# Delta-rule scan: state projection in column strips with a new PE order, and pair-product broadcasts as a float32r high part plus remainder

**Trace summary.** How to read it: one execution, slowest core, us unless ns; L and a number is a source line. 1 busy time by engine, 2 the same in 40 slices (tenths; PEclk the granted TensorE clock), 3 DMA queues, 4 the chain that set the end, 5 groups by cost and what they waited for, 6 DMA issues and landing times. The chain is left out here.

```text
span 9359.4 us, 85230 instructions
## 1 busy us (share of the span) xinstructions
PE 7315.6 (78%) x26320; PEld 5018.9 (54%) x26320; DVE 5066.0 (54%) x6686; ACT 2531.8 (27%) x4696; POOL 2123.1 (23%) x2410
## 2 busy tenths in 40 slices
PE   3888588887878788888698899675453988999799
PEld 1766466666666666666454587332222862222487
DVE  3888655555555555555565532247878753333322
ACT  1222222222222222222243311124441223333111
POOL 0555543343334333433211011000000000000011
PEclk6999755555555555555599899886565558888899
DMA  4333412111111211111111100321111221111200
GB/s 141 135 131 134 123 45 57 46 50 46 46 50 48 57 46 50 46 46 48 68 59 63 52 27 31 125 66 34 27 27 24 61 45 37 36 27 28 98 22 31
DMA packets 626848, 545.65 MB, mean 58 GB/s; under 512 B 460721, under 2 KB 537009, under 8 KB 593329
## 3 DMA queue, kind: packets, MB, share of 16 engines
q1 hardware_dynamic: 626528, 541.45, 20.1%
HBM read 380.02 MB, written 161.35 MB: 58 GB/s over the span
## 5 line engine op out<-in xcount | busy, mean ns | idle before, releaser
L885 POOL TENSOR_TENSOR ffn_hid_low<-ffn_hid,ffn_hid_high 128x512 fp32r<-128x512 f32 x128 | 164.6, 1286 | 3564.1 <-ACT ffn_hid_high L875 3564.1
L1305 PEld LDWEIGHTS scan_z_ps<-scan_X,scan_ST 128*128 128x128 f32 x4096 | 901.0, 332 | 25.9 <-issue 14.3
L1305 PE MATMUL scan_z_ps<-scan_X,scan_ST 128*128 128x32 f32 x4096 | 890.1, 396 | 0.0
L297 PE MATMUL proj_acc<-proj_xn,proj_w 128*128 128x512 f32 x3072 | 731.6, 401 | 124.6 <-ACT proj_decay L343 87.7
L2267 PE MATMUL attend_ot<-attend_e,attend_v 128*64 128x512 f32 (+3 forms) x1280 | 681.4, 622 | 91.4 <-ACT attend_e L2294 91.4
L297 PEld LDWEIGHTS proj_acc<-proj_xn,proj_w 128*128 128x128 f32 x3072 | 595.8, 195 | 260.6 <-ACT proj_decay L343 90.6
L1550 DVE TENSOR_TENSOR scan_P<-scan_G,scan_z_ps 128x256 f32<-128x256 f32 x512 | 213.6, 417 | 852.2 <-PE scan_z_ps L1377 380.8
L1290 PE MATMUL scan_bc_ps<-scan_stage,scan_ones 128*128 128x512 f32 x512 | 477.5, 1035 | 193.0 <-ACT scan_Pq L1135 178.1
L1891 PE MATMUL csum_sc<-csum_qk 96*128 96x512 f32 (+3 forms) x640 | 289.2, 568 | 395.3 <-ACT csum_e L1915 350.0
L390 DVE SCALAR_TENSOR_TENSOR proj_y<-proj_raw,proj_cw,proj_y 128x2048 f32<-128x2048 f32 x144 | 575.7, 3998 | 19.1 <-DVE proj_y L386 2.6
L1453 POOL TENSOR_TENSOR scan_stage<-scan_X,scan_k 128x384 f32<-128x384 f32 (+3 forms) x448 | 436.4, 1011 | 626.1 <-ACT scan_k L1135 626.1
(11 more groups left out here) (225 smaller groups left out, 14777.6 us busy)
## 6 DMA issues: line engine op xcount, KB each, us to landing
scan_abar<-decays SPq DMA_DIRECT2D x64, 1024.0 KB, 4.6
csum_qk<-qk SPq DMA_DIRECT2D x96, 256.0 KB
cmax_qk<-qk SPq DMA_DIRECT2D x96, 256.0 KB
attend_qk<-qk SPq DMA_DIRECT2D x96, 256.0 KB
proj_beta_rows<-beta SPq DMA_DIRECT2D x16, 1024.0 KB, 8.1
stream_k<-proj_res SPq DMA_DIRECT2D x16, 1024.0 KB, 3.9
stream_beta_k<-proj_resb SPq DMA_DIRECT2D x16, 1024.0 KB, 3.9
stream_beta_v<-proj_resb SPq DMA_DIRECT2D x16, 1024.0 KB, 3.8
```

The costliest lines, as they stand in the source:

```text
L297: mm = pe.matmul(acc[:, (j * TT + t) % 8, :], w[:, u, wh, j, k, :], xn[:, xh, k, t * TOK:(t + 1) * TOK], start=(p == 0 and k == 0), stop=( ...
L1305: mm = pe.matmul(z_ps[:, u % 2, :, :, h], ST[:, a, g, :], X[:, c, :, :, 4 * e:4 * e + 4, h].rearrange("p w t b -> p (w t) b"), start=(a == ...
```

**Timings so far.**

| what | value |
|---|---|
| median of 3 runs | 9357.21 us (9354.1 to 9375.66) |
| profiled execution: time, span | 9361.14 us, 9359.4 us |
| busy in the span: PE, PEld, DVE, ACT, POOL | 7315.6, 5018.9, 5066.0, 2531.8, 2123.1 us |
| mean granted clock of the span | 0.722 |
| first and last `solve` of the scan phase start at | 1152.1 and 4636.5 us |

**Reference program.**

```
def step(St, inp):
    kt, qt, vt, at, bt = inp
    Sk = jnp.einsum('bhij,bhj->bhi', St, kt)
    err = Sk - vt
    Sn = at[..., None] * St - (bt[..., None] * err)[..., None] * kt[:, :, None, :]
    ot = jnp.einsum('bhij,bhj->bhi', Sn, qt)
    return (Sn, ot)
```

**Modification.** The diff touches `scan_phase` alone. It has five parts.

1. `project_state` swaps its operands. The weights are now the 32 columns of keys and queries of a head, and the 128 columns of that head's state move. The four head groups `g` go to four column strips of the array, 32 columns each (`tile_position=(0, 32 * g)`), and land in 32 partitions each of a new PSUM tile `zt_ps`. The result is transposed against what is needed, so ACT copies it (`turn_z`) and PE turns it back into `z_ps` with four matmuls against the identity (`turn_back`).
2. `spread` is two float32r matmuls in place of one float32 matmul: ACT rounds the staged products to float32r (`round_stage`, tile `high`), POOL subtracts (`remainder`, tile `low`), and PE adds the products of ones with both.
3. PE's `body` is written in another order, and `gram_next` and `gram_block` are cut in pieces; the second piece of `gram_block` comes behind the last `cross` of a block.
4. The three small copies of `evacuate` (steps 0 to 2) move from ACT to DVE; the one of step 3 stays on ACT.
5. ACT's body is reordered, `X` is laid out by block, `kc` holds two pairs and is filled by a separate `relay_k`; in DVE's even block two `scale_state` move ahead of the second `solve`.

```diff
@@ scalar @@
+            def round_stage(it, pu, f):
+                act.wait_ge(staged, NSTAGE * q + (2, 4, 5, 7)[f])
+                reach(act, bc_done, 4 * q + f - 1)
+                reach(act, low_done, 4 * q + f - 1)
+                copy(high[:, f % 2], stage[:, 4 * f:4 * f + 4, :]).then_inc(high_done, 1)
...
+            def turn_z(n):
+                act.wait_ge(zt_done, n + 1)
+                reach(act, pq_done, n)
+                copy(zT[:, :, :], zt_ps[:, :, :]).then_inc(zt_evac, 1)
@@ tensor @@
             def spread(it, pu, f):
-                pe.wait_ge(staged, NSTAGE * q + (2, 4, 5, 7)[f])
+                pe.wait_ge(low_done, 4 * q + f + 1)
...
-                pe.matmul(bc_ps[:, :, :], ones[:, :], stage[:, 4 * f:4 * f + 4, :],
-                          start=True, stop=True).then_inc(bc_done, 1)
+                pe.matmul(bc_ps[:, :, :], ones_r[:, :], high[:, f % 2], start=True, stop=False)
+                pe.matmul(bc_ps[:, :, :], ones_r[:, :], low[:, f % 2], start=False, stop=True).then_inc(bc_done, 1)
...
                     for g in range(NG):
-                        h = GH * g + a
-                        mm = pe.matmul(z_ps[:, u % 2, :, :, h], ST[:, a, g, :],
-                                       X[:, c, :, :, 4 * e:4 * e + 4, h].rearrange("p w t b -> p (w t) b"),
-                                       start=(a == 0 and g == 0), stop=True, skip_group_check=True)
+                        mm = pe.matmul(zt_ps[32 * g:32 * g + 32, a, :],
+                                       X[:, c, e, :, :, :, GH * g + a].rearrange("p w t b -> p (w t b)"),
+                                       ST[:, a, g, :], start=True, stop=True, tile_position=(0, 32 * g))
                 if quarters[-1] == 3:
-                    mm.then_inc(pq_done, 1)
+                    mm.then_inc(zt_done, 1)
+            def turn_back(it, u):
+                pe.wait_ge(zt_evac, n + 1)
+                reach(pe, oz_done, n - 1)
+                for a in range(GH):
+                    mm = pe.matmul(z_ps[:, u % 2, :, :, a::GH].rearrange("p w b g -> p g (w b)"),
+                                   zT[:, a, :], idt[:, :], start=(a == 0), stop=True, skip_group_check=True)
+                mm.then_inc(pq_done, 1)
...
             def body(it, u, left):
+                if e == 0 and not is_first(p):
+                    update_state(p, (0, 1))
                 turn_u(n, e, c, 0)
                 if left >= 1:
-                    gram_next(it, u)
+                    gram_next(it, u, (0,))
                 cross(n, e, z, 0)
                 if e == 0:
                     if not is_first(p):
-                        update_state(p, (0, 1))
...
+                        update_state(p, (2, 3))
+                elif left >= 1:
+                    spread(it, pu + 1, 2)
+                turn_u(n, e, c, 1)
+                if left >= 1:
+                    gram_next(it, u, (1,))
+                cross(n, e, z, 1)
+                if left >= 1:
+                    gram_next(it, u, (2, 3))
+                if e == 0:
+                    if left >= 2:
+                        spread(it, pu + 1, 0)
+                elif left >= 1:
+                    spread(it, pu + 1, 3)
+                turn_u(n, e, c, 2)
+                if e == 0:
+                    project_state(it, u + 1, (0, 1))
+                elif left >= 1:
+                    turn_k(p, pu)
+                cross(n, e, z, 2)
+                if left >= 1:
+                    project_state(it, u + 1, (2, 3) if e == 0 else range(4))
+                    turn_u(n, e, c, 3)
+                    if e == 0 and left >= 2:
+                        spread(it, pu + 1, 1)
+                    turn_back(it, u + 1)
+                    gram_block(it, u + 1, 0)
                     cross(n, e, z, 3)
+                    gram_block(it, u + 1, 1)
@@ gpsimd @@
+            def remainder(it, pu, f):
+                pool.wait_ge(high_done, 4 * q + f + 1)
+                reach(pool, bc_done, 4 * q + f - 1)
+                pool.tensor_tensor(low[:, f % 2], stage[:, 4 * f:4 * f + 4, :], high[:, f % 2], ALU.subtract).then_inc(low_done, 1)
...
             def body(it, u, left):
                 if u % 2 == 0 and left >= 2:
+                    remainder(it, u // 2 + 1, 2)
+                    remainder(it, u // 2 + 1, 3)
                     prepare(it, u // 2 + 1)
                 if u % 2 == 1 and left >= 4:
                     stage_products(it, u // 2 + 2)
+                    remainder(it, u // 2 + 2, 0)
+                    remainder(it, u // 2 + 2, 1)
@@ vector @@
+            def evacuate(n, b):
+                dve.wait_ge(tr_done, 4 * n + b + 1)
+                if b == 1:
+                    dve.tensor_copy(u8T[:, :], tr_ps[:, 0:P]).then_inc(tr_evac, 1)
+                else:
+                    dve.tensor_copy(u4T[0:64, b // 2], tr_ps[0:64, 0:P]).then_inc(tr_evac, 1)
```

More of the change, by code:

```diff
@@ L989, in scan_phase @@
         stage = sb("stage", [P, 16, SUBS * H])
+        high = sb("high", [P, 2, 4, SUBS * H], F32R)
+        low = sb("low", [P, 2, 4, SUBS * H], F32R)
+        ones_r = sb("ones_r", [P, P], F32R)
         Tt = sb("Tt", [P, 6, SUBS, H])
@@ L1233, in prologue @@
                 relay(0, 1)
-                spread(0, 1, 0)
+                relay_k(0, 1)
+                turn_z(0)
+                round_stage(0, 1, 0)
+                round_stage(0, 1, 1)
             def body(it, u, left):
@@ L1314, in gram_block @@
+            def gram_block(it, u, part):
+                it, u = following(it, u)
                 n, e, pu = it * 2 * PAIRS + u, u % 2, u // 2
                 p = it * PAIRS + pu
-                pe.wait_ge(relaid, p + 1)
-                reach(pe, graml_masked, n)
                 k = k4[:, pu % 2]
-                x = X[:, pu % 2].rearrange("p w t b h -> p (w t) b h")
+                x = X[:, pu % 2, e].rearrange("p w t b h -> p (w t) b h")
                 s = 4 * e
-                pe.matmul(gr_ps[0:64, 0:P], k[:, s].rearrange("p h t -> p (h t)"), x[:, :, s + 1, :], start=True, stop=True)
@@ new lines, in gram_next @@
+            def gram_next(it, u, groups):
+                n, pu = it * 2 * PAIRS + u, u // 2
+                nt, nu = following(it, u + 1)
+                if groups[0] == 0:
+                    pe.wait_ge(relaid_k, it * PAIRS + pu + 1)
+                    pe.wait_ge(relaid, nt * PAIRS + nu // 2 + 1)
+                    pe.wait_ge(gram1_masked, n + 1)
+                x = X[:, (nu // 2) % 2, nu % 2].rearrange("p w t b h -> p (w t b) h")
+                for g in groups:
+                    mm = pe.matmul(gr_ps[:, g * P:(g + 1) * P], kc[:, pu % 2, GH * g:GH * (g + 1), :].rearrange("p h t -> p (h t)"),
+                                   x[:, :, GH * g:GH * (g + 1)], start=True, stop=True)
+                if groups[-1] == 3:
+                    mm.then_inc(graml_done, 1)
@@ L1399, in prologue @@
                     spread(0, 0, f)
-                gram_block(0, 0)
-                project_state(0, 0)
-                spread(0, 1, 0)
+                gram_block(0, 0, 0)
+                gram_block(0, 0, 1)
+                project_state(0, 0, range(4))
+                turn_back(0, 0)
             def body(it, u, left):
@@ L1412, in body @@
                     if not is_first(p):
-                        update_state(p, (0, 1))
-                    turn_u(n, e, c, 1)
-                    if left >= 2:
-                        spread(it, pu + 1, 1)
-                    cross(n, e, z, 1)
-                    if not is_first(p):
-                        update_state(p, (2, 3))
-                    turn_u(n, e, c, 2)
-                    if left >= 2:
-                        spread(it, pu + 1, 2)
-                    cross(n, e, z, 2)
@@ L1536, in prologue @@
                 stage_products(0, 0)
+                for f in range(4):
+                    remainder(0, 0, f)
                 prepare(0, 0)
                 stage_products(0, 1)
+                remainder(0, 1, 0)
+                remainder(0, 1, 1)
             def body(it, u, left):
                 if u % 2 == 0 and left >= 2:
+                    remainder(it, u // 2 + 1, 2)
+                    remainder(it, u // 2 + 1, 3)
                     prepare(it, u // 2 + 1)
@@ L1636, in body @@
                 decay(z, 2, 4, d8[:, c, e, 0])
-                dve.wait_ge(tr_done, 4 * n + 1)
+                evacuate(n, 0)
+                if e == 0 and not first:
+                    scale_state(p - 1, 2)
+                    scale_state(p - 1, 3)
                 scale_u(*[U4[:, z, 0].rearrange("p h t -> p t h")] * 2, whole[:, 4 * e + 1], us_scaled)
@@ L1643, in body @@
                 solve(n, e, c, z, 1)
-                if e == 0 and not first:
-                    scale_state(p - 1, 2)
-                    scale_state(p - 1, 3)
-                dve.wait_ge(tr_done, 4 * n + 2)
+                evacuate(n, 1)
                 dve.wait_ge(us_scaled, 4 * n + 1)
```

159 lines of the change are left out of this document (72 added, 87 removed).

**Outcome.** The kernel now needs 5.3% less time.

The changed kernel takes 8857.96 us in the median of 4 runs (8841.54 to 8876.01); the kernel before took 9355.65 us beside it. The ratio is 0.9466, with a 95% interval of 0.9439 to 0.9493. The forecast of 9050 had the sign right and was 192 us too slow; its range ended 12 us above the result.

What follows compares the result with a forecast made beforehand. Bound by the step chain round DVE, PE, ACT and PE, neither PE nor DVE full. A pair: 51.6 + 0.7 contention - 3.0 clock = 49.3 us, 5.1 less; over 62 pairs -314, +4 prologue: 9050 us, range 8870 to 9290.

Steps and rivals of the forecast that it cites:

- clock credit of 1.5: Step 3 of each block: clock risen again when cross starts, cross 0.9 less and second Gram piece 0.6 less.
- step 3 of the odd block: Whole projection, 4.2 us, now in the chain with transpositions, turn_back, Gram pieces and cross: 12.4 us, before 5.79.
- price of 0.13 a record: New projection's matmul records: 0.13 us each, 4.2 for a whole projection against 7.03; ends 0.06 and 0.24.
- U is long ready: Odd block, step 3: U done before the transpositions (0.85 us) behind the projection, so they need not wait for it.
- The even block's step 3: PE works in a row from solve to second Gram piece, then mask_block: 10.0 us before the clock credit, formerly 13.74.
- `mask_block`'s new wait: Step 3: mask_block waits for the second Gram piece (1.2 us) behind cross, and the next solve queues behind mask_block.
- even 0 and 2: Even block: step 0 at 4.4 us (before 4.45), step 2 at 7.0 with DVE in out_sum until 6.9 (before 8.05).
- even 1 and odd 1: Step 1: even block 3.8 us (before 4.97); odd block the bare 3.6, both projection halves gone (before 6.27).
- My 0.7 a pair for contention: POOL's remainder and prepare slowing DVE: 0.7 us a pair added; bounds 0 and 5.9 once.
- which one, I had guessed wrongly: Shared port, step 2 of the even block: the output product could wait out one whole remainder, 1.3 us.
- Four strips abreast: Rival: projection at 0.06 us a record, the odd block's 4.2 become 2; 47.1 a pair, 8915 us, chance 0.10.
- The slow ones: Rivals on the projection's strips: no overlap, about 9390 us, chance 0.07; weight loads wait too, 9640 us, chance 0.06.

Runs made afterwards that it cites:

- e2: The kernel before with only the column strips, turn_z, turn_back and the layout of X they need; 8824.19 us, ratio 0.9429 to the kernel before.
- e1: The changed kernel with the same projection matmuls ordered one column strip after another instead of four in turn; 8821.04 us, ratio 0.9446 to the kernel before.
- e9: The changed kernel with the second Gram piece ahead of the last cross of a block instead of behind it; 8744.70 us, ratio 0.9349 to the kernel before.
- e6: The changed kernel with each broadcast as one float32 matmul again, without round_stage and remainder; 8812.21 us, ratio 0.9412 to the kernel before.
- e7: The changed kernel with the three small copies of each block on ACT again; 8767.31 us, ratio 0.9368 to the kernel before.
- e4: The changed kernel with the next block's work ahead of step 3's transposition on PE, and ACT reordered to suit; 8525.02 us, ratio 0.9118 to the kernel before.

**Why the prediction was off.**

The forecast's pair, with its clock credit of 1.5 in each block's step 3, reads 4.4, 3.8, 7.0, 8.5 and 6.0, 3.6, 4.4, 10.9; the measured means stand in the table.

- **The step that failed is step 3 of the odd block**, "the whole projection now stands in the chain: 4.2". Its price of 0.13 a record was too dear: 32 records took 1.11 us at the upper clock (0.035) and 1.94 at the lower one in e2 (0.061), the end of my range, to which I had given a chance of 0.10. "U is long ready" was wrong with it: the projection starts 1.22 us ahead of the `solve` and is over before U is ready, 2.34 us after the `solve` starts, so the chain holds 2.3 to 2.4 there instead of 4.2. That is 1.8 of the 2.0 us by which this step came in short. Some 0.9 of the 2.34 is not the solve itself but its `U` beside POOL (1.16 for 0.27).
- **The price alone does not decide it.** e1 comes near my price in the odd block, 2.56 to 4.10 us, and its step 3 is 8.58. With it the clock is up for the transposition, `turn_back` and the first Gram piece as well; my credit of 1.5 a block covered only `cross` and the second piece. In the changed kernel that credit was earned in part: the last `cross` took 1.45 us on average in the even block and 1.54 in the odd one, between 2.08 and the 1.16 that I had credited. Price and clock were one account, and I had booked them as two.
- **The even block's step 3** came out at 8.67 against 8.5: the projection was hidden, as said, but by more than I saw (PE idles 4.41 us, not 0.5). That the number is so close is partly luck, since the idle time and the clock behind it were both misjudged.
- **`mask_block`'s new wait** was there, 1.81 us on average, and moving the piece ahead of `cross` gained 113 us (e9).
- **The small steps**: even 0 and 2 were 0.6 and 0.5 shorter than said, even 1 and odd 1 0.3 and 0.8 longer. Odd 1 holds three `scale_u` that took 2.29 us on average beside POOL instead of some 0.8. My 0.7 a pair for contention was too little: what DVE's instructions with two SBUF inputs (`U`, `scale_u`, `scale_state`, the output product) take above the shortest of their kind rose from 1.6 to 4.0 us a pair. Not all of it is in the chain. In the pair shown the output product, which had started first, was not held, 1.20 us (2524.15 to 2525.35); it was `remainder` that took 2.23. That goes with the Trainium skill, "SBUF — State Buffer", "SBUF: two separate sides": one of the two has the shared port for a whole instruction; which one, I had guessed wrongly.
- **The rivals.** Four strips abreast, 47.1 a pair, is the one that came closest to the 46.51. Its price was right, and of its 2 us in the odd block's chain the wait for U took the place. Neighbours were not kept to two at a time: at the upper clock the records start in fours within about 20 ns, 0.11 us from one four to the next. The slow ones fell. The Trainium skill, "TensorE: Matmul & The Clock Gate", Part 3, The mechanism, lets weight loads overlap matmuls in flight only when the row groups differ; the 0.035 us a record in four column strips of the same rows disagrees with it. The gain of 2.38 times that the same part measures for three column strips is on the side of these runs.

Summed over the steps the forecast was 2.1 us a pair too long, and its 0.7 for contention, which the measured steps contain already, makes it 2.8: 174 us over 62 pairs. The pair that I had counted from, 54.37, was 0.3 shorter than the mean of 54.67, which is 19 more, and the pairs beyond the 62 give 15. Against that stand 8 us more ahead of the first `solve` and the 15.9 behind the last. Together that is the 183 to 184 us between the forecast's -310 and the -493 of the profiled executions (8868.04 less 9361.14). How much of the gains of e6 and e7 comes from DVE meeting POOL at another place, and how much from the clock that follows, stays open: no run moved POOL alone.

**What to carry to other kernels.**

Cut a long piece of work that stands in a chain, and the next wait decides what the cut is worth: two edits that clear the same place don't add, and the way to find that out is to run each alone. When the cut leaves an engine idle ahead of a dense row, put the row's independent work into the gap; it comes out of the chain (e4), and on PE it can also bring the clock. In e4 the mean granted clock of step 3 rose from 0.64 to 0.76 in the even block and from 0.90 to 0.97 in the odd one, though the even block's last `cross` took 1.8 us or more in 40 of 58 pairs. Price a piece and the clock of what stands behind it together.
